# Audio tower, one core: second layer norm from centred parts, means beside the gates, queries in one bank, third expert layer with tokens streaming, and a new order of all work

### What is the reference?

```python
y = depthwise_conv(x, w, stride=2, taps=5) + b            # 32 x 375 x 64
yn = (y - mean_tc(y)) * rsqrt(var_tc(y) + 1e-3) * gamma + beta
h = where(yn > 0, yn, alpha * yn)
q, k, v = split(layernorm(h) @ W_qkv + b_qkv)             # q and k less their own means
k2 = l2norm_over_tokens(k*k / sum(k*k)); q2 = l2norm_over_channels(q*q / sum(q*q))
h = h + (v + q2 @ (k2.T @ v) / sqrt(N)) @ W_out + b_out
f = layernorm(h)
top 2 of 6 experts by softmax(relu(f @ r1 + br1) @ r2 + br2), gates = softmax of the two weights
expert(f) = relu(relu(f @ w1 + b1) @ w2 + b2) @ w3 + b3
out = h + sum of the gated experts
```

### What does the change do?

The whole program is written anew; all engines have a new order of work, most buffers have two slots, and each operation has its own semaphore. The arithmetic differs in these places:

- The third expert layer has the weights `w3` (64 columns) as the stationary operand and streams 375 tokens of `e2g`; batch 0 goes to partitions 0 to 63 of `bt`, batch 1 to partitions 64 to 127. Three transposes bring the sum back to tokens on partitions.
- The queries of both batches go to one bank, one batch on each half of the partitions. Their fourth powers have a tile of their own, and their norms come from three small products.
- The products of keys and values, and of queries with them, take two batches at once (128 columns instead of 65); the sum of fourth powers of keys has three products of its own.
- The second layer norm's input is put together from parts whose mean over channels is already zero. The means of the residual are carried as two more rows beside the 24 gates, and the third layer adds them with rows of ones in `b3_parts`.
- The transposes of `hb`, its ScalarE pass, the six `bn_stats` of a pair and the pass that subtracted the mean are gone.

```diff
-            def third_layers(n, slot, B_, half):
...
-                    dst = bt[0:TP, g * C:(g + 1) * C]
-                    nc.tensor.matmul(dst, gateT[:, slot, g, :], b3_parts[:, :],
-                                     start=True, stop=False)
-                    for j in range(J):
-                        i = nc.tensor.matmul(dst, e2g[:, j, g, :], w3[:, j, :],
-                                             start=False, stop=j == J - 1)
-                i.then_inc(EO.sem, 1)
-
...
+                    pe.wait_ge(GATED_21.sem, GATED_21.at(p4))
+                    for b in range(2):
+                        nc.tensor.matmul(bt[b * C:(b + 1) * C, 0:T], b3_parts[:, :],
+                                         gateT[:, slot, b * NT:(b + 1) * NT, :], start=True, stop=False)
+                    for j in range(J):
+                        for b in range(2):
+                            i = nc.tensor.matmul(bt[b * C:(b + 1) * C, 0:T], w3[:, j, :],
+                                                 e2g[:, slot, j, b * NT:(b + 1) * NT, :], start=False, stop=j == J - 1)
+                    i.then_inc(THIRD_PRODUCT.sem, 1)
...
+                        i = nc.tensor.transpose(bt[0:TP, j * 128:(j + 1) * 128], e_out[:, slot, j, :], ident)
+                    i.then_inc(OUT_TURNED.sem, 1)
...
+                    act.wait_ge(THIRD_PRODUCT.sem, THIRD_PRODUCT.at(p4))
+                    nc.scalar.activation(e_out[:, slot, :, :], bt[:, 0:T].rearrange("p (j t) -> p j t", j=NT), ACT.Copy).then_inc(THIRD_COPIED.sem, 1)
...
+                    V.tensor_tensor(y_out[:, slot, :, :, :],
+                                    bt[0:TP, 0:384].rearrange("p (j b c) -> p b j c", j=NT, b=2),
+                                    y_out[:, slot, :, :, :], ALU.add).then_inc(RESIDUAL_ADDED.sem, 1)
...
                     for j in range(NT):
-                        i = nc.tensor.transpose(bx[0:TP, j * 128:(j + 1) * 128], hb[:, slot, j, :],
-                                                ident)
...
-                    pe.wait_ge(XT.sem, XT.at("copy1", a + 1))
-                else:
-                    pe.wait_ge(L1.sem, L1.at("moved", a))
-                split_product(bx[:, 0:T], l1, Q0, 128, h_).then_inc(QC.sem, 1)
...
+                    for b in range(2):
+                        col, rhs = Q0 - b * C, l1[:, 1 - slot, b * NT:(b + 1) * NT, :]
+                        nc.tensor.matmul(bx[:, 0:T], stack_hi[:, col:col + P], rhs, start=b == 0, stop=False)
+                        i = nc.tensor.matmul(bx[:, 0:T], stack_lo[:, col:col + P], rhs, start=False, stop=b == 1)
+                    i.then_inc(QUERIES.sem, 1)
...
+                    act.wait_ge(Q_SQUARED.sem, Q_SQUARED.at(p1))
+                    nc.scalar.activation(q4[:, 1 - slot, :, :], q2[:, 1 - slot, :, :], ACT.Square).then_inc(Q_FOURTH.sem, 1)
...
-                    pe.wait_ge(KE.sem, KE.at(4, a))
-                    if F:
-                        pe.wait_ge(BN.sem, BN.at("var_eps", f))
-                    elif M:
-                        pe.wait_ge(RT.sem, RT.at("shifted", m))
-                    for h_ in range(2):
-                        for j in range(NT):
...
+                    for j in range(NT):
+                        i = nc.tensor.matmul(bs[0:TP, AT0 + 2 * j:AT0 + 2 * j + 2], q4[:, 1 - slot, j, :], batches[:, :],
+                                             start=True, stop=True, skip_group_check=True)
...
+                    for j in range(NT):
+                        i = nc.tensor.matmul(bs[:, 2 * VW:2 * VW + 1],
+                                             k4[:, 1 - slot, 2 * j:2 * j + 2, :].rearrange("p b c -> p (b c)"), tokens[:, :],
+                                             start=j == 0, stop=j == NT - 1, skip_group_check=True)
...
+                    for j in range(NT):
+                        i = nc.tensor.matmul(bs[:, 0:2 * VW],
+                                             k2[:, 1 - slot, 2 * j:2 * j + 2, :].rearrange("p b c -> p (b c)"),
+                                             v[:, 1 - slot, j, :, :].rearrange("p b c -> p (b c)"),
+                                             start=j == 0, stop=j == NT - 1, skip_group_check=True)
...
+                    for j in range(NT):
+                        i = nc.tensor.matmul(bt[0:TP, 2 * j * VW:2 * (j + 1) * VW], q2[:, 1 - slot, j, :], kvn[:, 1 - slot, :],
+                                             start=True, stop=True, skip_group_check=True)
...
-                    for g in range(G):
-                        i = V.bn_stats(st2[:, g, :], h2[:, slot, g, :])
...
-                        dve.wait_ge(YR.sem, YR.at(1, b - 2))
-                    V.tensor_tensor(h2[:, slot, :, :].rearrange("p (b j) c -> p b j c", b=2),
-                                    hT, att_v[:, :, :].rearrange("p (b j) c -> p b j c", b=2),
-                                    ALU.add).then_inc(AT.sem, 1)
...
+                    nc.gpsimd.tensor_tensor(hv[:, 1 - slot, :, :].rearrange("p (j b) c -> p j b c", j=NT), centred(hc[:, 1 - slot, :]),
+                                            v[:, 1 - slot, :, :, 0:C], ALU.add).then_inc(H_PLUS_V.sem, 1)
+
+                    pool.wait_ge(H_PLUS_V.sem, H_PLUS_V.at(p1))
+                    nc.gpsimd.tensor_tensor(hvb[:, 1 - slot, :, :], hv[:, 1 - slot, :, :], b_wide[:, :, :], ALU.add).then_inc(B_OUT_ADDED.sem, 1)
+
+                    pool.wait_ge(ATT_SCALED.sem, ATT_SCALED.at(p1))
+                    pool.wait_ge(B_OUT_ADDED.sem, B_OUT_ADDED.at(p1))
+                    nc.gpsimd.tensor_tensor(h2[:, 1 - slot, :, :], hvb[:, 1 - slot, :, :], att[:, 1 - slot, :, 0:C], ALU.add).then_inc(H2.sem, 1)
...
+                    nc.scalar.activation(
+                        sq1[:, slot, :].rearrange("p (j c) -> p j c", j=NT),
+                        bx[0:TP, 0:NT * 130].rearrange("p (j c) -> p j c", j=NT)[:, :, 0:128], ACT.Square).then_inc(SQUARED1.sem, 1)
+
+                    nc.scalar.activation(hc[:, slot, :], bx[0:TP, 0:NT * 130], ACT.Copy).then_inc(MOVED1.sem, 1)
...
+            V.tensor_scalar(centre_f[:, 0:128], centre, flip, None, ALU.mult)
+            V.tensor_scalar(centre_f[:, 128:130], average[:, 0:128:C], flip, None, ALU.mult
...
+                    act.wait_ge(H2.sem, H2.at(p2))
+                    nc.scalar.activation(sq2[:, :, :], h2[:, slot, :, :], ACT.Square).then_inc(SQUARED2.sem, 1)
...
+                    dve.wait_ge(SQUARED2.sem, SQUARED2.at(p1))
+                    V.tensor_reduce(ln2[:, 0, :], sq2[:, :, :], AX, ALU.add).then_inc(SUM2.sem, 1)
+
+                    dve.wait_ge(SUM2.sem, SUM2.at(p1))
+                    V.tensor_scalar(ln2[:, 1, :], ln2[:, 0, :], 1.0 / C, EPS_LAYER, ALU.mult, ALU.add).then_inc(VAR_EPS2.sem, 1)
...
+                    V.scalar_tensor_tensor(out=mean[:, slot, 0, :, :], in0=hc[:, slot, :].rearrange("p (j c) -> p j c", j=NT)[:, :, 128:130],
+                                           scalar=b_mean[:, :], in1=v[:, slot, :, :, C], op0=ALU.add, op1=ALU.add)
...
+                    V.tensor_tensor(mean[:, slot, 1, :, :], mean[:, slot, 0, :, :],
+                                    att[:, slot, :, C].rearrange("p (j b) -> p j b", j=NT), ALU.add)
...
+                    V.tensor_copy(gate_mean[:, :, :, 0], mean[:, slot, 1, :, :])
...
+            V.memset(b3_parts[32:34, :], 1.0)
...
```

More of the change, by code:

```diff
@@ L31, in at, with __init__ @@
         return len(self.steps) * pair + self.steps[step]
[L34 to L42, removed]
+class Done:
+    def __init__(self, sem):
+        self.sem = sem
+    def at(self, pair):
+        return pair + 1
 def audio_tower(nc, x, w, const, out, E, H, RH, TAPS):
@@ L67, in audio_tower @@
     assert P == 128 and C == H and T == NT * TP and TIN == 2 * T and TAPS == 5 and B % 4 == 0
-    Q0, K0, V0, E0, R0 = 0, P, P + C, P + 2 * C, P + 2 * C + E * H
+    VW = C + 2
+    KV = C + VW
+    Q0, K0, V0, E0 = C, P + C, P + 2 * C, P + 2 * C + VW
+    R0 = E0 + E * H
     W0 = R0 + P - 2 * RH
     WCOLS = W0 + P
-    FILLS = 15
     GATES = 4 * E
+    ROWS = 34
+    BR1 = TAPS + 6 + 2 * J
+    LG0, BN0, AT0 = 134, 180, 184
     with ExitStack() as ctx:
@@ L93, in audio_tower @@
         rank_in = sb("rank_in", [128, E + 2])
-        rank = rank_in[:, 0:E]
         minus_half = sb("minus_half", [128, G])
+        tokens = sb("tokens", [TP, 1])
+        batches = sb("batches", [128, 2])
         stack = sb("stack", [128, WCOLS])
@@ L145, in audio_tower @@
[L145 to L148, removed]
+        xT = sb("xT", [128, 2, TIN + 4])
+        y = sb("y", [128, 2, T])
+        stats = sb("stats", [128, 2, 6])
+        bn = sb("bn", [128, 2, 12])
+        yn = sb("yn", [128, 2, NT, TP])
+        h = sb("h", [128, 2, NT, TP])
+        sq1 = sb("sq1", [TP, 2, G * C])
+        hc = sb("hc", [TP, 2, NT * 130])
+        ln1 = sb("ln1", [TP, 2, 3, G])
@@ L149, in audio_tower @@
+        t1 = sb("t1", [TP, 2, G, C])
+        hl1 = sb("hl1", [TP, 2, G, 2, C], F16)
+        l1 = sb("l1", [128, 2, G, TP], F16)
```

(274 more changed lines are left out.)

1391 lines of the change are left out of this document (581 added, 810 removed).

### What did one profiled run look like?

How to read it: one execution, slowest core, us unless ns; L and a number is a source line. 1 busy time by engine, 2 the same in 40 slices (tenths; PEclk the granted TensorE clock), 3 DMA queues, 4 the chain that set the end, 5 groups by cost and what they waited for, 6 DMA issues and landing times.

```text
span 397.7 us, 9437 instructions
## 1 busy us (share of the span) xinstructions
PE 345.9 (87%) x2678; PEld 275.0 (69%) x2678; DVE 294.9 (74%) x1163; ACT 272.5 (69%) x570; POOL 160.7 (40%) x165
## 2 busy tenths in 40 slices
PE   0437787799999999999999999999999999899894
PEld 0226576567878686968686878788787878687564
DVE  5445375788787888889797988888988887658540
ACT  1355545787887778787878787868787885845650
POOL 0040426162717172635354453627171818162210
PEclk9999999999999999999999999999999999999998
DMA  4211001000110101020202020201010000000000
GB/s 113 59 37 41 22 19 33 8 1 2 28 33 27 35 18 44 8 50 0 58 0 58 0 58 0 58 0 49 9 42 16 19 0 21 1 21 2 19 20 22
DMA packets 29581, 10.44 MB, mean 26 GB/s; under 512 B 24958, under 2 KB 29430, under 8 KB 29558
## 3 DMA queue, kind: packets, MB, share of 16 engines
q1 hardware_dynamic: 29044, 10.03, 10.1%
q10 hardware_dynamic: 514, 0.13, 0.2%
HBM read 7.09 MB, written 3.07 MB: 26 GB/s over the span
## 4 chain that ended last, share of the span: by engine, by line
issue 31%; PE 31%; POOL 19%; DVE 8%; ACT 6%; DMA 2%; POOLq 1%; SPq 0%; DVEq 0%; ACTq 0%
PE bt L500 7%; PE bh L404 5%; POOL at L312 3%; POOL ln L353 3%; POOL ln L346 3%; PE bt L551 3%; POOL hl L304 2%; POOL hl L308 2%; POOL bn L329 2%; DMA x_in<-x_dram 2%; PE bx L666 2%; PE bx L427 2%; PE bh L382 2%; PE bl L374 2%; POOL kn L339 2%
## 5 line engine op out<-in xcount | busy, mean ns | idle before, releaser
L698 ACT ACTIVATE e<-bh,cols 128x375 f32<-128x375 f32 x192 | 101.1, 571 | 3.4 <-PE bh L404 1.8
L404 PE MATMUL bh<-e,w 128*128 128x375 f32 x192 | 76.9, 496 | 0.9
L500 PE MATMUL bt<-w,e2g 128*125 128x64 f32 x576 | 72.6, 277 | 0.0
L500 PEld LDWEIGHTS bt<-w,e2g 128*125 128x125 f32 x576 | 69.1, 189 | 0.6
L937 DVE TENSOR_TENSOR e2g<-e,bk 128x375 f32<-128x375 f32 x96 | 51.9, 542 | 5.5 <-ACT e L698 2.8
L925 DVE SCALAR_TENSOR_TENSOR y<-xT,cols,y 128x375 f32<-128x375 f32 x64 | 38.9, 608 | 4.7 <-ACT y L786 3.0
L329 POOL TENSOR_TENSOR bn<-bn,minus_half 128x1 f32<-128x1 f32 x16 | 9.0, 560 | 81.0 <-DVE bn L1146 81.0
L339 POOL TENSOR_TENSOR kn<-kn,minus_half 64x2 f32<-64x2 f32 x16 | 11.2, 698 | 69.1 <-DVE kn L1248 69.1
L382 PE MATMUL bh<-l,stack_hi 128*128 128x375 f16 x96 | 31.0, 324 | 9.2 <-ACT e L698 9.1
L404 PEld LDWEIGHTS bh<-e,w 128*128 128x128 f32 x192 | 31.1, 190 | 9.1 <-ACT e L698 4.5
L427 PE MATMUL bx<-const_in,x_in 125*128 125x125 f32 x96 | 18.9, 312 | 17.8 <-DMA x_in<-x_dram 9.6
(11 more groups left out here) (163 smaller groups left out, 871.7 us busy)
## 6 DMA issues: line engine op xcount, KB each, us to landing
x_in<-x_dram SPq DMA_DIRECT2D x32, 187.5 KB
out_dram<-y_out SPq DMA_DIRECT2D x32, 93.8 KB
stack<-stack_dram SPq DMA_DIRECT2D x1, 320.0 KB
const_in<-squares_const SPq DMA_DIRECT2D x1, 192.0 KB, 2.2
w<-w_dram SPq DMA_DIRECT2D x1, 192.0 KB
w<-w_dram ACTq DMA_DIRECT2D x1, 96.0 KB
head<-head_dram SPq DMA_DIRECT2D x1, 48.2 KB
pick_in<-pick_const SPq DMA_DIRECT2D x1, 36.0 KB
```

The source lines that it names most:

```text
L404: nc.tensor.matmul(bh[i % 2][:, 0:T], w2[:, j, :], e1[:, j, b * NT:(b + 1) * NT, :], start=True, stop=True).then_inc(E2P.sem, 1)
L500: i = nc.tensor.matmul(dst, e2g[:, j, g, :], w3[:, j, :], start=False, stop=j == J - 1)
L698: nc.scalar.activation(dst[:, j, b * NT:(b + 1) * NT, :], bh[i % 2][:, 0:T].rearrange("p (j t) -> p j t", j=NT), ACT.Relu, bias=bias[:, j: ...
```

### How fast was the old version?

| | |
|---|---|
| median of 3 runs | 400.15 us (398.9 to 400.66) |
| profiled execution, and its span | 399.62 us, 397.7 us |
| TensorE matmul busy | 345.9 us (87%), 2678 records |
| TensorE weight loads busy | 275.0 us (69%) |
| VectorE busy | 294.9 us (74%) |
| ScalarE busy | 272.5 us (69%) |
| GpSimd busy | 160.7 us (40%) |
| mean DMA rate | 26 GB/s |

### Faster or slower?

Faster: a run takes 7.0% less time than it did.

The changed kernel takes 372.14 us (median of 4 runs, 370.46 to 373.59) against 400.4 us for the kernel before on the same chip: ratio 0.930, 95% interval 0.925 to 0.935, so 7% faster. The profiled executions have spans of 368.6 and 397.7 us.

The account below looks back on a forecast made before the run. TensorE was taken to set the pace in the steady state. Its list was to fall by about 2.1 us a pair, 1.8 of it showing in 15 or so full steps, 27 us in all: 373 us, range 356 to 397.

Parts of the forecast that it names:

- Main cause: Third layer on TensorE: passes to different 64-column halves run side by side, about 2.1 us a pair instead of 4.27.
- The step: Steady step of 20.9 us: TensorE's list falls by about 2.1 us a pair, of which 1.8 comes through.
- a term put at nearly nothing: Products of keys, values and queries on TensorE: they change form but hardly their sum; no size given.
- Number of steps and the two ends: Whole kernel: 1.8 us saved in 15 or so full steps, 27 us; no change counted in filling and draining.
- The rest of the rewrite: VectorE loses about 2.5 us a pair net and doesn't become the new bound; ScalarE stays near 16 us.
- The rival named in the prediction: Third layer's halves run in turn, or gates hold TensorE up: 402 us; no own chance (half a per cent 0.06, slower 0.14).
- The other half of that rival: Gates crossing from one step into the next hold TensorE up by as much as is saved: 402 us; no own chance.

### Why the prediction held, and which of its steps didn't

- **Main cause, right.** TensorE set the pace, and the forecast was that the third layer's two 64-column halves run side by side and take 2.1 us instead of 4.27. They take 2.17. The Trainium skill, TensorEngine Tiling (Array Packing), Tiling Modes, counts 128x64 as two independent tiles, and the trace agrees: with the weights padded to the full width the same matmuls took 4.12 us and the kernel 401.8 us, and with the old third layer alone put back it took 403.9 us, against 372.1 for the changed kernel and 400.2 to 400.4 for the kernel before. So within the rewritten program this one part is worth the whole gain; the new third layer in the old program was not tried.
- **The step, right in sum, partly by luck.** A steady step was to lose 1.8 us and lost 1.80 (20.89 to 19.09). The forecast took 2.1 us off TensorE's list and let 1.8 of it come through, with no row for the missing 0.3. What took it was a term put at nearly nothing: the products of keys, values and queries were to cost the same in their new form; they went from 2.55 us to 2.84 (distances of starts in the traces), because the sums of fourth powers, two columns or one wide, cost nearly as much (0.63 and 0.65) as products 132 columns wide (0.78). The third layer's 2.10 less these 0.29 make 1.81. The rest nearly cancels: TensorE's idle time fell from 0.76 to 0.34 us a step, and its other matmuls took about as much more.
- **Number of steps and the two ends, wrong.** The sum had 15 full steps at 1.8 us and nothing at the ends. Only eleven intervals between third layers ran at the full period in the kernel before, and twelve in the changed one; eleven gave 19.8 us. The filling, in which no third layer runs, gave 6.1 and the draining 3.2. The misses offset each other, so the 373 us that was forecast lies closer to the measured 372.1 than its terms deserve. In the draining TensorE still has a third layer per pair, which the forecast left out: with the old third layer put back, the part from the twelfth third layer on is 78.74 us in place of 67.83. Of these 10.9 us the first four intervals have 1.8 to 2.1 each and the last 3.1, about 2 of which are a lower granted clock in the last third layer (0.60 over the last 10.9 us, for the most part 1.2 GHz).
- **The rest of the rewrite doesn't pay in time.** VectorE fell by 2.1 us a step (2.5 were forecast) and ScalarE stayed at 16 us, but neither was the bound. Without the new third layer the rewritten program is 0.9% slower than the kernel before: in the profiled executions its filling is 4.6 us shorter, eleven steps are 2.6 us and the draining 7.8 us longer. Most of the longer draining is one interval, from the 13th to the 14th third layer, 20.30 us against 14.89; about 2 us are the lower clock at the end.
- **The rival named in the prediction**, that the halves run one after the other and nothing is gained, stood at 402 us. With the weights padded to the full width, so that the passes do run one after the other, the kernel took 401.8. The other half of that rival, that the gates hold TensorE up, did not come: in a steady step of the changed kernel the trace has no idle time of TensorE ahead of the third layer, and 0.96 us ahead of the last pair's alone.

Which part of the reordering shortens the filling and lengthens the draining was not tried.

### What carries over to other kernels?

Where TensorE is the bound and an output is only 64 channels wide, make the weights stationary and write two independent products to partitions 0 to 63 and 64 to 127: here this nearly halved the time of the layer, 4.12 to 2.17 us, and the transposes back cost 0.38. Swapping the operands alone gives nothing (4.12 us at full width against 4.27 before), so the halves are the point. When work is saved per step, count the steps that run at the full period from the trace, and price the filling and draining separately.

### What was new about the hardware?

- The halves overlap even when the queue doesn't alternate them. With all of batch 0 ahead of all of batch 1, batch 1's first matmul started 0.82 us after batch 0's, between its third and fourth pass (a pass is one of the two records of a float32 matmul), and the layer took 2.99 us. A pass alone takes 0.317 us (four of the second layer in 1.27), so a half takes about 0.17 + 6 x 0.317 = 2.07 us; had batch 1 waited until batch 0's sixth pass had started, at 0.18 + 5 x 0.317 = 1.77 us, the layer would have taken 3.84 us. The Trainium skill, TensorE: Matmul & The Clock Gate, The mechanism (Part 3), says that matmuls start and end strictly in program order; for two column halves this trace differs, and the measurement decides. Alternating the halves still saved another 0.82 us.
- Around the half-width layer the matmuls start farther apart. In the changed kernel the layer starts 0.25 us after the matmul ahead of it, and the next matmul 0.41 us after the last pass; with the weights padded to the full width these were 0.18 and 0.32 us. What takes the difference was not tried.
- In the first 70 us the mean granted clock was 0.86 in the changed kernel and 1.00 in the one before. From 40 to 80 us it was 0.66 to 0.79 in each ten, a mix of 2.4 and 1.2 GHz; in the ten ahead of that TensorE was busy for 6.74 us. Yet the first third layer came 6.1 us earlier. With only the order of the third layer's matmuls altered, which leaves the program up to there as it was, the same stretch had 0.98, and the first third layer came no earlier (91.74 us against 90.76). So a lower granted clock in a stretch where TensorE is idle for half of the time (busy for 35.63 of 70 us) did not show in the time here.
